# Row maxima over pairs of key chunks, a fifth probability buffer and a longer lag in a causal attention and mixture kernel

## The chip, the cores and the metric

The kernel runs as one program on one core of a Trainium2 chip. The metric is the device time of one execution in microseconds (us). TensorE is called PE here, VectorE DVE, ScalarE ACT, GpSimd POOL and SyncE SP, as in the profile.

## What is computed

Per batch row (2 of them, 2048 tokens, 512 features) one transformer layer: an adaptively modulated layer norm, causal attention with 16 query heads of 32 features over 4 key heads and rotary positions, an output projection, and then a soft mixture of 16 experts. Cut to the part that the change touches:

```python
q = q * cos + rotate_half(q) * sin
k = k * cos + rotate_half(k) * sin
qg = q.reshape(b, t, HKV, G, D)
attn = jnp.einsum('bikgd,bjkd->bkgij', qg, k) * scale
attn = jnp.where(causal, attn, jnp.finfo(dt).min)
p = jax.nn.softmax(attn.astype(jnp.float32), axis=-1).astype(dt)
out = jnp.einsum('bkgij,bjkd->bikgd', p, v).reshape(b, t, H * D)
return out @ Wo
```

## The kernel before, in words

Each batch row goes through four phases, which all five engines end together (`end_phase`): layer norm and transposes; projections and attention; output projection and second layer norm; the mixture. The change lies in the second phase.

Queries and keys are held as pairs of float16 numbers, a high and a low part, stacked over 96 partitions (`q_stack`, `k_stack`), so that one matmul gives a product of nearly float32 precision. The softmax takes each row's maximum off before the exponential, and the maximum enters the product as a 97th row of the stacks. So the maxima of a head must be known before its scores are computed for good.

Attention works head by head; a head's scores are 20 units (`UNITS`, k = 0 to 19), of keys by 512 queries: twelve of 1024 columns, four of 896 and four of 384 (the last two kinds lie on the diagonal). 320 units u make a batch row. PE's order is written out by hand (`attend`, L1616): at step u it computes the scores of unit u+2 (`scores`, L1575), then the row products for the maxima of the head two further on (`score_rows`, L1542), then the values of unit u-2 (`values`, L1594), where 2 is `LAG`.

A unit's path is this: `scores` into two PSUM banks; ACT's exponential (L819) into `p32`, which has four buffers; POOL or DVE takes off the bfloat16 high part (a view of the upper halves of the same numbers) and leaves the rest in `p_lo` (POOL L667, DVE L1186; which of the two is in `ON_POOL`: 14 units of a head on POOL, 6 on DVE); `values` multiplies both parts with the value stack, 65 columns at a time, into PSUM bank 4, which ACT empties (L808). The exponential of u waits for the values of u-4 (its buffer).

The maxima of a head are 40 row products (`MAX_UNITS`: 16 blocks of 128 queries by their chunks of 512 keys), two at each step: PE writes one of three PSUM banks in a ring (5, 6, 7; `maxima_ring`), DVE takes its maximum over the row (`take_maximum`, L1164). PE waits for a bank until DVE is through with the third product before (`ring_free`). At the end of a head DVE makes the row of negative maxima, PE turns it, ACT copies it (L796), and SP moves it into `q_stack`. Heads 0 and 1 get their maxima ahead of attention; so heads 0 to 13 carry the row products of the head two further on, and 14 and 15 carry none. In heads 4, 8 and 12 DVE also splits the finished outputs of four heads (`split_outputs`, L1205 and L1208), and PE and ACT turn them (L1562, L801). POOL normalises each finished head (L652, L655).

SP loads half of what the third phase needs ahead of the loop over heads, as one 2 MB load of the residual input (`x_st`).

Of the kernel before, what the change touches and what calls it, by code (L numbers as in the profile page):

```python
# [21 lines left out]
P = 128  # L22
# [12 lines left out]
LAG = 2  # L35
# [35 lines left out]
MAX_UNITS = [(i, p) for i in range(NT) for p in range(i // 4 + 1)]  # L71
NA = len(MAX_UNITS)

AHEAD = 2
UT = H * NU
ON_POOL = [(u % 10 not in (2, 5, 8) if u < (H - AHEAD) * NU else u % 5 in (1, 3)) for u in range(UT)]
# [32 lines left out]

NM = (H - AHEAD) * NA  # L110
ROW_STEP = 1
# [51 lines left out]
def program(nc, x, wq, bq, wk, bk, wv, bv, wo, gamma, beta, mu, scale, w1, b1, w2, b2, cond, wmod, cos_tab, sin_tab, out):  # L163
    mu_dram = nc.dram_tensor("mu_scratch", [P, E, 2 * KT * S], FP16, kind="Internal").ap()
    l_dram = nc.dram_tensor("logits_scratch", [E, S, T], F32, kind="Internal").ap()
    qk_dram = nc.dram_tensor("qk_scratch", [HKV + 1, 2, P, T], FP16, kind="Internal").ap()
    x1_dram = nc.dram_tensor("x1_scratch", [B, T, D], F32, kind="Internal").ap()
    keep = ExitStack()
    with keep:
# [3 lines left out]
        def sem(name):  # L173
# [9 lines left out]
        mask_kq = sb("mask_kq", [P, P], BF16)  # L183
        onesf = sb("onesf", [P, P], F32)
# [70 lines left out]
        neg_max = sb("neg_max", [P, NT], FP16, ctx)  # L255
        max_t = sb("max_t", [NT, P], FP16, ctx)
# [11 lines left out]
        p_hi = p32[:, :, :].bitcast(BF16)[:, :, 1:4 * BANK:2]  # L268
# [48 lines left out]
        ld_c, ld_small, ld_wmod, ld_mu, ld_x, ld_w, ld_xr, ld_parts, st_parts = (  # L317
            sem(n) for n in ("ld_c", "ld_small", "ld_wmod", "ld_mu", "ld_x", "ld_w", "ld_xr", "ld_parts", "st_parts"))
# [19 lines left out]
            sem(n) for n in ("pj_ps", "pj_sb", "pj_sum", "pj_hi", "pj_lo"))  # L338
        first_ps, first_max = sem("first_ps"), sem("first_max")
# [63 lines left out]
        def _(sp):  # L403
# [30 lines left out]
            with sp.Fori(0, B) as b:  # L434
# [28 lines left out]
                for n, (blk, c) in enumerate(PROJ):  # L463
# [8 lines left out]
                    before = (blk, c, m)  # L472
                    if n + 1 == N_FIRST - 2:
                        stack_chunk(*before)
                        before = None
# [3 lines left out]
                load(x_st, x[b].rearrange("(t p) d -> p t d", p=P), ld_xr)  # L479
# [12 lines left out]
                end_phase(sp, b, 1)  # L492

# [86 lines left out]
        def _(pool):  # L580
# [28 lines left out]
            pool.tensor_copy(pick_b2[:, :], pick_f[:, :]).then_inc(consts, 1)  # L609

# [8 lines left out]
            with pool.Fori(0, B) as b:  # L619
# [25 lines left out]

                def normalise(n):
# [11 lines left out]
                def attend():  # L658
                    for u in range(UT):
# [3 lines left out]
                        if ON_POOL[u]:  # L663
# [3 lines left out]
                            pool.tensor_tensor(p_lo[:, u % 4, 0:w], p32[:, u % 4, 0:w], p_hi[:, u % 4, 0:w],  # L667
# [5 lines left out]
                for n in range(NPJ):  # L673
                    add_turned(n + 1)
                    low_halves(n)
                attend()
                end_phase(pool, b, 1)
                pool.wait_ge(ld_xr, (b + 1) * 16)
                settle(pool)

                def residual(t):

                    pool.wait_ge(y_done, b * NT + t + 1)
# [50 lines left out]
        def _(act):  # L734
# [26 lines left out]
            with act.Fori(0, B) as b:  # L761
# [28 lines left out]

                def maxima_row(r, bank):
# [19 lines left out]
                def attend():  # L811
                    for u in range(UT):
# [6 lines left out]
                        act.activation(p32[:, u % 4, 0:w], scores_of(u, w), ACT.Exp, scale=SM_SCALE).then_inc(exp_done, 1)  # L819
                        for kind, i in (ITEMS_AT[u - 1] if u else []):  # L820
                            if kind == "row":
                                maxima_row(i, RING_BANK[kind, i])
                            elif kind == "turn":
                                outputs_quarter(i // 4, i % 4, RING_BANK[kind, i])
                    evacuate(H - 1, 3)

                for n in range(NPJ):
                    high_halves(n)
# [163 lines left out]
        def _(dve):  # L992
# [106 lines left out]
            with dve.Fori(0, B) as b:  # L1099
# [59 lines left out]
                def take_maximum(w):  # L1159

                    i, p = MAX_UNITS[w % NA]
# [14 lines left out]
                def attend():  # L1176
                    for u in range(UT):
# [4 lines left out]
                        if not ON_POOL[u]:  # L1182

                            w = width(UNITS[k][1])
                            dve.wait_ge(exp_done, b * UT + u + 3)
                            dve.tensor_tensor(p_lo[:, u % 4, 0:w], p32[:, u % 4, 0:w], p_hi[:, u % 4, 0:w],  # L1186
                                              ALU.subtract).then_inc(lo_dve, 1)
                        for kind, i in ITEMS_AT[u]:
                            if kind == "unit":
# [268 lines left out]
        def _(pe):  # L1458
# [44 lines left out]
            pe.sem_inc(pv_done, 4)  # L1503
            late_r, last_r = pe.alloc_register("late"), pe.alloc_register("last")
            with pe.Fori(0, B) as b:
# [45 lines left out]

                def maxima_row(r, bank):
# [12 lines left out]
                def ring_free(item):  # L1565

                    held = RING_HELD[item]
                    if held and held[0] == "unit":
                        pe.wait_ge(a_max, b * NM + held[1] + 1)
                    elif held and held[0] == "row":  # L1570
# [23 lines left out]
                def values(u):  # L1594
# [11 lines left out]
                    for kt, q0 in tiles:  # L1606
                        for qt in range(q0 // P, 4):

                            for part in (p_hi, p_lo):
                                mm = pe.matmul(ps[:, 4, qt * VW:(qt + 1) * VW], part[:, u % 4, at:at + P], v_stack[:, g, kt, :],  # L1610
                                               start=(kt == 0 and qt == 0 and part is p_hi),
                                               stop=(kt == 4 * j + 3 and part is p_lo), skip_group_check=True)
# [3 lines left out]
                def attend():  # L1616

                    pe.wait_ge(first_max, (b + 1) * (AHEAD * NF) + 2)
# [229 lines left out]
```

## Time and profile before

| | us |
|---|---|
| median of 3 runs (lowest, highest) | 2985.59 (2984.69, 2986.59) |
| the profiled execution | 2987.28 |
| its span in the trace | 2985.5 |
| PE, DVE, ACT, POOL busy in the span | 2483.4, 1865.8, 1278.8, 1336.3 |

The profile's busy times are sums over the span, and the phases have different limits: attention runs from about 289 to 805 us in the first batch row and from 1719 to 2235 in the second. Matmuls overlap and their ends are modelled, so that PE reads as busier than its work is. Windows below are cut at the first exponential of a head, so that their length is the head's period. In the page's slices the granted clock of PE is at its upper level in most of attention.

### The profile page before, as it was taken

To read this page: it belongs to the slowest core of one execution; us is meant where nothing else is said; L and a number is where in the kernel's file an instruction comes from. 1 tells how busy PE (TensorE), PEld (TensorE's weight loads), DVE (VectorE), ACT (ScalarE), POOL (GpSimd) and SP (SyncE) were. 2 spreads that over 40 slices of the span, in tenths; PEclk is the share of its full clock that TensorE was granted. 3 is DMA by queue.
4 is the path that set the end of the run, shared out by engine and by line. 5 is a ranking of instruction groups with operands and counts; after the bars stand their busy time and mean duration, and the time that the engine had idled before them with its cause. 6 is when DMAs were issued, how large, how long until landed. Compare 5 with 4: busy or idle time off the path is not lost.

```text
span 2985.5 us, 57990 instructions
## 1 busy us (share of the span) xinstructions
PE 2483.4 (83%) x20992; PEld 1424.3 (48%) x21016; DVE 1865.8 (62%) x2802; ACT 1278.8 (43%) x1834; POOL 1336.3 (45%) x880
## 2 busy tenths in 40 slices
PE   6578888888735999999966888888874499999998
PEld 3434555555512555554433355555552255555544
DVE  3548999999685333333636789899977633333363
ACT  1131656655625444443212265656562534444321
POOL 0035888888662000004732489888875300000374
PEclk9579999999876999999987999999997599999999
DMA  4222000000010122223432210000001022221343
GB/s 172 95 94 91 14 13 18 7 2 2 5 64 31 65 75 75 74 75 99 150 117 88 75 48 13 13 13 2 2 2 67 13 80 75 75 75 68 93 137 114
DMA packets 110845, 178.32 MB, mean 60 GB/s; under 512 B 15813, under 2 KB 61894, under 8 KB 108774
## 3 DMA queue, kind: packets, MB, share of 16 engines
q1 hardware_dynamic: 110278, 170.38, 17.4%
q8 instruction: 178, 2.92, 0.4%
q10 hardware_dynamic: 288, 4.19, 0.3%
q14 instruction: 101, 0.83, 0.1%
HBM read 109.39 MB, written 65.01 MB: 58 GB/s over the span
## 4 chain that ended last, share of the span: by engine, by line
PE 47%; POOL 25%; issue 15%; DVE 7%; ACT 2%; DMA 1%; DVEq 1%; POOLq 0%; SPq 0%; ACTq 0%
POOL p_lo L667 19%; PE ps L1704 11%; PE ps L1727 11%; PE ps L1768 4%; PE ps L1771 4%; PE ps L1769 4%; PE ps L1717 2%; PE ps L1537 2%; PE ps L1677 1%; PE ps L1474 1%; POOL xf L690 1%; PE ps L1745 1%; PE ps L1546 1%; POOL cos L652 1%; PE ps L1751 1%
## 5 line engine op out<-in xcount | busy, mean ns | idle before, releaser
L667 POOL TENSOR_TENSOR p_lo<-p 128x1024 f16<-128x1024 f32 (+2 forms) x424 | 777.1, 1855 | 172.8 <-ACT p L819 171.2
L819 ACT ACTIVATE p<-ps 128x1024 f32<-128x1024 f32 (+2 forms) x640 | 569.5, 895 | 334.3 <-PE ps L1610 330.9
L1164 DVE TENSOR_REDUCE row_max<-ps 128x1 f32<-128x512 f32 (+2 forms) x1120 | 610.2, 599 | 76.2 <-PE ps L1549 44.8
L727 POOL TENSOR_TENSOR o_th<-o_th,token_max 128x512 f32<-128x512 f32 x128 | 189.2, 1504 | 932.1 <-ACT token_max L964 838.1
L1546 PE MATMUL ps<-k_stack,q_stack 96*128 96x512 f16 (+3 forms) x1280 | 391.9, 358 | 88.9 <-DVE row_max L1164 67.9
L1610 PE MATMUL ps<-v_stack,p 128*128 128x65 f16 x4352 | 365.4, 197 | 48.1 <-POOL p_lo L667 46.9
L1588 PE MATMUL ps<-q_stack,k_stack 97*128 97x512 f16 (+3 forms) x1280 | 373.2, 362 | 35.5 <-ACT p L819 30.2
L1610 PEld LDWEIGHTS ps<-v_stack,p 128*128 128x128 bf16 x4352 | 316.5, 100 | 106.0 <-POOL p_lo L667 65.1
L1610 PE MATMUL ps<-v_stack,p_lo 128*128 128x65 f16 x4352 | 364.0, 197 | 0.0
L1704 PE MATMUL ps<-xn_th,mu_ring 128*128 128x512 f16 x1024 | 327.2, 387 | 11.9 <-ACT o_th L914 7.6
L1186 DVE TENSOR_TENSOR p_lo<-p 128x1024 f16<-128x1024 f32 (+1 forms) x216 | 313.8, 1458 | 29.5 <-ACT p L819 29.5
L1354 DVE TENSOR_REDUCE half_max<-l_st 128x1 f32<-128x1024 f32 x64 | 78.1, 1220 | 398.0 <-ACT l_st L909 398.0
L1727 PE MATMUL ps<-xln_h,o_tl 128*128 128x512 f16 x1024 | 320.2, 379 | 0.0
L1610 PEld LDWEIGHTS ps<-v_stack,p_lo 128*128 128x128 f16 x4352 | 302.9, 100 | 21.6 <-issue 4.0
L1546 PEld LDWEIGHTS ps<-k_stack,q_stack 96*128 96x128 f16 x1280 | 121.6, 99 | 268.5 <-DVE row_max L1164 152.8
L1424 DVE TENSOR_TENSOR o_tl<-o_th 128x512 f16<-128x512 f32 x128 | 162.5, 1281 | 93.8 <-ACT o_th L944 84.0
L1704 PE MATMUL ps<-xn_tl,mu_ring 128*128 128x512 f16 x512 | 198.1, 387 | 0.0
L1727 PE MATMUL ps<-xln_l,o_tl 128*128 128x512 f16 x512 | 194.1, 379 | 0.0
L1769 PE MATMUL ps<-so_l,o_th 128*128 128x512 f16 x512 | 193.9, 379 | 0.0
L1768 PE MATMUL ps<-so_h,o_th 128*128 128x512 f16 x512 | 193.7, 378 | 0.0
L1771 PE MATMUL ps<-so_h,o_tl 128*128 128x512 f16 x512 | 192.9, 377 | 0.0
L944 ACT ACTIVATE o_th<-o_th 128x512 f32<-128x512 f32 x128 | 79.0, 628 | 231.4 <-POOL o_th L727 231.4
(234 smaller groups left out, 4066.2 us busy)
## 6 DMA issues: line engine op xcount, KB each, us to landing
logits_scratch<-l_st SPq DMA_DIRECT2D x64, 512.0 KB, 4.3
o_th<-logits_scratch SPq DMA_DIRECT2D x128, 256.0 KB, 3.0
w_sb<-in_L_ffn_W_dram SPq DMA_DIRECT2D x64, 256.0 KB, 2.8
q_stack<-qk_scratch SPq DMA_DIRECT2D x96, 128.0 KB, 2.8
qk_scratch<-o_tl SPq DMA_DIRECT2D x40, 256.0 KB, 2.2
mu_ring<-mu_scratch SPq DMA_DIRECT2D x32, 256.0 KB, 4.9
x_scratch<-xf SPq DMA_DIRECT2D x32, 256.0 KB, 2.0
xn_th<-x_scratch SPq DMA_DIRECT2D x8, 1024.0 KB, 8.5
```

What stands on the lines that cost most here:

```text
L667: pool.tensor_tensor(p_lo[:, u % 4, 0:w], p32[:, u % 4, 0:w], p_hi[:, u % 4, 0:w], ALU.subtract).then_inc(lo_pool, 1)
L819: act.activation(p32[:, u % 4, 0:w], scores_of(u, w), ACT.Exp, scale=SM_SCALE).then_inc(exp_done, 1)
L1164: dve.reduce_max(row_max[:, (w // NA + AHEAD) % 2, i, p:p + 1], ps[:, RING_BANK["unit", w], 0:cols], AX.X).then_inc(a_max, 1)
L1186: dve.tensor_tensor(p_lo[:, u % 4, 0:w], p32[:, u % 4, 0:w], p_hi[:, u % 4, 0:w], ALU.subtract).then_inc(lo_dve, 1)
L1546: mm = pe.matmul(ps[:, bank, 0:w], q_stack[0:SROWS, g % 2, h, i * P:(i + 1) * P], k_stack[0:SROWS, g, p * BANK:p * BANK + w], start=True, ...
L1588: mm = pe.matmul(ps[:, bank, col:col + QC - q0], k_stack[:, g, kt * P:(kt + 1) * P], q_stack[:, g % 2, h, j * QC + q0:(j + 1) * QC], start ...
L1610: mm = pe.matmul(ps[:, 4, qt * VW:(qt + 1) * VW], part[:, u % 4, at:at + P], v_stack[:, g, kt, :], start=(kt == 0 and qt == 0 and part is ...
L1704: mm = pe.matmul(ps[:, q, :], mu_ring[:, t % 3, left, k, :], right[:, k, q * BANK:(q + 1) * BANK], start=(m == 0), stop=(m == 3 * KT - 1))
L1727: mm = pe.matmul(ps[:, 6, :], num_t[:, r, left, a, :], (xln_h, xln_l)[right][:, a, :], start=(a == 0 and left == right), stop=(a == NT - 1 ...
L1768: pe.matmul(ps[:, t % NB, :], c_hi[:, r, at], so_h[:, e, :], start=(e == 0), stop=False)
L1769: pe.matmul(ps[:, t % NB, :], c_hi[:, r, at], so_l[:, e, :], start=False, stop=False)
L1771: pe.matmul(ps[:, t % NB, :], c_lo[:, r, at], so_h[:, e, :], start=False, stop=(e == E - 1))
```

## The change

Three things at once.

1. Where two neighbouring chunks of 512 keys both count for a block of queries, their maximum is taken over the pair. From max(a, b) = a + relu(b - a), PE computes the product with the first chunk, and with the difference of the two chunks of keys (`score_gains`); ACT takes relu of that into `gain` (L875, three buffers); DVE adds the first product and takes the row maximum in one custom operation (L1258). 40 row products become 16 single ones (6 of 512 columns, 2 of 384, 4 of 256, 4 of 128) and 12 pairs; the products on PE stay 40, two of them 128 columns wider, with two masks more. The differences of the keys are made by POOL and ACT while the keys are projected, stored to memory and loaded as a stack by 12 DMAs. ACT's `gain_of` stands behind the exponential one unit after its product.
2. `LAG` goes from 2 to 3 and the probability buffers from four to five (`UR`); the fifth lies in `x_t`. The exponential of u waits for the values of u-5.
3. DVE takes 7 of a head's 20 low parts (three of 1024 columns, two of 896, two of 384; 5632 columns, where it was 5376), POOL 13; where a maximum is due at the same step, DVE's low part is cut in two, with that maximum between the halves.

Beside it the residual input is loaded in two halves, the second after the phase.

```diff
-LAG = 2
+LAG = 3
+UR = 5
-MAX_UNITS = [(i, p) for i in range(NT) for p in range(i // 4 + 1)]
+def max_units():
+
+    units = []
+    for i in range(NT):
+        paired = [p for p in (0, 2) if p + 1 <= i // 4 and (p + 1 < i // 4 or i % 4 >= 2)]
+        for p in range(i // 4 + 1):
+            if p in paired:
+                units.append((i, p, True))
+            elif p - 1 not in paired:
+                units.append((i, p, False))
+    return units
+MAX_COST = [BANK if pair else min((i + 1) * P - p * BANK, BANK) + P // 2 for i, p, pair in MAX_UNITS]
+MAX_STEP = [sum(MAX_COST[:m]) * NU // sum(MAX_COST) for m in range(NA)]
-ON_POOL = [(u % 10 not in (2, 5, 8) if u < (H - AHEAD) * NU else u % 5 in (1, 3)) for u in range(UT)]
+ON_POOL = [(u % 20 not in (1, 4, 7, 10, 13, 16, 19) if u < (H - AHEAD) * NU else u % 5 in (1, 3)) for u in range(UT)]
...
-            at[u] += [("unit", n * NA + m) for m in range(k * NA // NU, (k + 1) * NA // NU)]
+            at[u] += [("diff", n * NQ + PAIRS_BEFORE[m]) for m in range(NA) if MAX_STEP[m] == k + 1 and MAX_UNITS[m][2]]
+            at[u] += [("unit", n * NA + m) for m in range(NA) if MAX_STEP[m] == k]
...
                 stack_chunk(*before)
-                load(x_st, x[b].rearrange("(t p) d -> p t d", p=P), ld_xr)
+                sp.wait_ge(st_kd, (b + 1) * 32)
+                settle(sp)
+                sp.wait_ge(pj_sb, (b + 1) * NPJ)
+                settle(sp)
+                for pair in range(2):
+                    for row, part in enumerate((0, 0, 1)):
+                        src = kd_dram[pair, part].rearrange("(h p) t -> p h t", p=DH)
+                        load(d_stack[pair][0][row * DH:(row + 1) * DH], src[:, 0:3], ld_kd)
+                        load(d_stack[pair][1][row * DH:(row + 1) * DH], src[:, 3:4], ld_kd)
+                load(x_st[:, 0:HT], x[b, 0:HT * P].rearrange("(t p) d -> p t d", p=P), ld_xr[0])
...
                 end_phase(sp, b, 1)
+                load(x_st[:, HT:NT], x[b, HT * P:T].rearrange("(t p) d -> p t d", p=P), ld_xr[1])
...
+                def difference(r):
+                    t0, t1 = (turned[:, T_SLOT[2 * r + a]] for a in range(2))
+                    pool.wait_ge(pj_sum, b * NCK + 2 * r + 2)
+                    pool.tensor_tensor(t1[:, 512:1024], t1[:, 0:512], t0[:, 0:512], ALU.subtract).then_inc(kd_sum, 1)
...
+                def gain_of(d, bank):
+                    act.wait_ge(a_diff, b * NDIFF + d + 1)
+                    if d >= 3:
+                        act.wait_ge(a_max, b * NM + pair_unit(d - 3) + 1)
+                    act.activation(gain[:, d % 3, :], ps[:, bank, :], ACT.Relu).then_inc(a_gain, 1)
...
+                    if pair:
+                        d = w // NA * NQ + PAIRS_BEFORE[w % NA]
+                        dve.wait_ge(a_gain, b * NDIFF + d + 1)
+                        settle(dve)
+                        dve.tensor_tensor_reduce(gain[:, d % 3, :], ps[:, RING_BANK["unit", w], :], gain[:, d % 3, :], 1.0, -3e38, ALU.add, ALU.max,
+                                                 row_max[:, (w // NA + AHEAD) % 2, i, p:p + 1]).then_inc(a_max, 1)
+                        return
...
-                            dve.tensor_tensor(p_lo[:, u % 4, 0:w], p32[:, u % 4, 0:w], p_hi[:, u % 4, 0:w],
-                                              ALU.subtract).then_inc(lo_dve, 1)
+                            for a, i in enumerate(takes[0:1] + [None]):
+                                low = dve.tensor_tensor(p_lo_r[u % UR][:, cuts[a]:cuts[a + 1] if takes else w],
+                                                        p32_r[u % UR][:, cuts[a]:cuts[a + 1] if takes else w],
+                                                        p_hi_r[u % UR][:, cuts[a]:cuts[a + 1] if takes else w], ALU.subtract)
+                                if i is not None:
+                                    take_maximum(i)
+                            low.then_inc(lo_dve, 1)
...
+                def score_gains(g, h, i, p, bank):
+                    three, one = d_stack[p // 2]
+                    keys = three[:, g] if g < 3 else one[:, 0]
+                    diagonal = p + 1 == i // 4
+                    mm = pe.matmul(ps[:, bank, :], q_stack[0:SROWS, g % 2, h, i * P:(i + 1) * P], keys, start=True, stop=not diagonal)
+                    if diagonal:
+                        for a in range(i % 4, 4):
+                            mm = pe.matmul(ps[:, bank, a * P:(a + 1) * P], identb[:, :], (mask_qk if a == i % 4 else mask_all)[:, :],
+                                           start=False, stop=(a == 3))
+                    return mm
```

The order of instructions shows three of these places; rows that read `REGISTER_ALU` or `ISA` alone are waits.

On DVE, in head 0, the low part of a unit and the maxima around it, before (L1186 is the low part, L1164 a row maximum):

```order
L1185 REGISTER_ALU
L1186 TENSOR_TENSOR p_lo<-p 128x384
L1163 REGISTER_ALU
L1164 TENSOR_REDUCE row_max<-ps 128x1
L1163 REGISTER_ALU
L1164 TENSOR_REDUCE row_max<-ps 128x1
```

and in the change (L1289 is the low part, L1258 the custom operation, whose second row writes the maximum):

```order
L1287 REGISTER_ALU
L1289 TENSOR_TENSOR p_lo<-p 128x512
L1253 REGISTER_ALU
L1261 TENSOR_REDUCE row_max<-ps 128x1
L1289 TENSOR_TENSOR p_lo<-p 128x512
L1253 REGISTER_ALU
L1256 REGISTER_ALU
L1258 ISA gain,row_max<-ps,gain 128x512
L1258 ISA row_max 128x1
```

A pair takes two rows and a second wait (L1256, for ACT's gain) where there were two reductions with a wait each, and a maximum stands between the halves of the low part.

On ACT, in the same head, the exponentials (L905) and the gains (L875) of the change; before it the exponentials stood one behind the other:

```order
L902 REGISTER_ALU
L905 ACTIVATE p<-ps 128x384
L872 REGISTER_ALU
L874 REGISTER_ALU
L875 ACTIVATE gain<-ps 128x512
L872 REGISTER_ALU
L874 REGISTER_ALU
L875 ACTIVATE gain<-ps 128x512
L891 REGISTER_ALU
L894 ACTIVATE sin<-ps 128x260
L905 ACTIVATE p<-ps 128x1024
```

The gains of one unit's products stand between its successor's exponential and the next; the next exponential is behind them.

On SP, ahead of the loop over heads, where before the load of `x_st` (here `xn_tl`) came right after the last store of a chunk:

```order
L448 DMA qk_scratch<-o_tl 128x2x512
L527 ISA
L529 REGISTER_ALU
L448 DMA w_l<-kd_scratch 32x3x512
L448 DMA w_h<-kd_scratch 32x512
```

The stack of differences (`w_l`, `w_h`, and for the second pair of chunks `sin`, `x_t`) is loaded here by twelve DMAs, and the residual input behind them.

## Rows read from the trace of the kernel before

**Rows 1.** Busy time by stretch: head 3 (ordinary), head 4 (splits), head 14.
```profile
core 0: us, PE busy (x) PEld busy (x) DVE busy (x) ACT busy (x) POOL busy (x), PEclk, DMA share, GB/s
383.00:414.20 31.20, 27.32 (x389) 17.84 (x387) 29.52 (x49) 19.04 (x26) 27.87 (x17) 1.00 0.06 18
414.20:453.10 38.90, 32.18 (x416) 20.74 (x413) 35.84 (x52) 22.55 (x29) 29.04 (x16) 0.91 0.05 12
752.20:779.80 27.60, 21.02 (x336) 14.96 (x332) 18.48 (x19) 18.45 (x25) 18.08 (x11) 0.94 0.01 2
```

**Rows 2.** Who waited for whom in that ordinary head: total us, times, longest.
```profile
ACT p L819 <- PE ps L1610: 11.7, 16, 1.9
PEld ps L1546 <- DVE row_max L1164: 5.1, 8, 1.0
...
PEld ps L1610 <- POOL p_lo L667: 1.8, 2, 1.1
```

**Rows 3.** Groups by shape on DVE in that head: busy us, mean ns.
```profile
L1164 DVE TENSOR_REDUCE row_max<-ps 128x1 f32<-128x512 f32 x28 | 18.0, 678 | 0.3 <-PE ps L1546 0.2
L1186 DVE TENSOR_TENSOR p_lo<-p 128x1024 f16<-128x1024 f32 x4 | 6.3, 1564 | 0.0
...
L1164 DVE TENSOR_REDUCE row_max<-ps 128x1 f32<-128x384 f32 x4 | 2.2, 552 | 1.2 <-PE ps L1549 1.2
```

**Rows 4.** Groups by shape on DVE in the mixture phase.
```profile
L1373 DVE TENSOR_TENSOR o_tl<-ps,o_tl 128x512 f16<-128x512 f32 x64 | 42.6, 685 | 67.4 <-ACT o_tl L919 67.4
...
L1380 DVE RECIPROCAL rden<-den_sum 128x1 f32<-128x1 f32 x16 | 2.6, 164 | 0.6
```

**Rows 5.** Groups by shape on POOL in the ordinary head.
```profile
L667 POOL TENSOR_TENSOR p_lo<-p 128x1024 f16<-128x1024 f32 x8 | 17.1, 2153 | 3.2 <-ACT p L819 3.2
L667 POOL TENSOR_TENSOR p_lo<-p 128x896 f16<-128x896 f32 x3 | 5.0, 1678 | 0.1
L667 POOL TENSOR_TENSOR p_lo<-p 128x384 f16<-128x384 f32 x4 | 5.0, 1246 | 0.0
```

**Rows 6.** Groups by shape on ACT, from the first head into the mixture.
```profile
L919 ACT ACTIVATE o_tl<-ps 128x512 f16<-128x512 f32 x64 | 36.5, 596 | 50.6 <-PE ps L1717 50.6
```

**Rows 7.** PE in order of time, packed steps of the ordinary head (start, us), values left out.
```profile
391.40 0.59 PE L1588 MATMUL ps<-q_stack,k_stack 97*128 97x512 f16 x2
391.83 0.59 PE L1546 MATMUL ps<-k_stack,q_stack 96*128 96x512 f16 x2
...
392.33 0.19 PE L1610 MATMUL ps<-v_stack,p 128*128 128x65 f16 x1
392.36 0.19 PE L1610 MATMUL ps<-v_stack,p_lo 128*128 128x65 f16 x1
...
392.82 0.60 PE L1588 MATMUL ps<-q_stack,k_stack 97*128 97x512 f16 x2
```

**Rows 8.** ACT in order of time, an exponential in the same steps.
```profile
393.07 1.02 ACT L819 ACTIVATE p<-ps 128x1024 f32<-128x1024 f32 x1 [0.39 <-PE ps L1610]
```

**Rows 9.** POOL, then ACT, in order of time about unit 10 of head 14.
```profile
763.99 4.73 POOL L667 TENSOR_TENSOR p_lo<-p 128x1024 f16<-128x1024 f32 x2
...
768.08 0.92 ACT L819 ACTIVATE p<-ps 128x896 f32<-128x896 f32 x1 [4.22 <-PE ps L1610]
```

**Rows 10.** SP's issues in order of time around the first head.
```profile
291.30 0.39 SPq L405 DMA_DIRECT2D xn_tl<-in_L_attn_x_dram  x1
...
316.93 1.27 SPq L405 DMA_DIRECT2D q_stack<-qk_scratch  x3
```

**Rows 11.** DMA issues from 170 to 300 us: count, KB each, median us to landing.
```profile
q_stack<-qk_scratch SPq DMA_DIRECT2D x24, 128.0 KB, 3.0
xn_tl<-in_L_attn_x_dram SPq DMA_DIRECT2D x1, 2048.0 KB, 8.2
```

**Rows 12.** PE in order of time: step 4 of head 0 begins its row products.
```profile
297.20 0.54 PE L1546 MATMUL ps<-k_stack,q_stack 96*128 96x512 f16 x2
```

**Rows 13.** POOL groups by shape from 819 to 875 us, the residual addition.
```profile
L684 POOL TENSOR_TENSOR xf<-xn_th,xn_tl 128x512 f32<-128x512 f32 x16 | 19.8, 1237 | 14.1 <-DVE xn_th L1238 14.1
```

More of the change, by code:

```diff
@@ L110, with pair_unit @@
 NM = (H - AHEAD) * NA
+NDIFF = (H - AHEAD) * NQ
+PAIR_UNITS = [m for m in range(NA) if MAX_UNITS[m][2]]
+def pair_unit(d):
+    return d // NQ * NA + PAIR_UNITS[d % NQ]
 ROW_STEP = 1
@@ L183, in program @@
         mask_kq = sb("mask_kq", [P, P], BF16)
+        mask_all = sb("mask_all", [P, P], BF16)
         onesf = sb("onesf", [P, P], F32)
@@ L255, in program @@
         neg_max = sb("neg_max", [P, NT], FP16, ctx)
+        gain = sb("gain", [P, 3, BANK], FP16, ctx)
         max_t = sb("max_t", [NT, P], FP16, ctx)
@@ L266, in program @@
         o_h, o_l = (w_h[:, 2 * part:2 * part + 2, :].rearrange("p k n -> p (k n)")[:, 0:T].rearrange("p (t n) -> p t n", t=NT) for part in range(2))
-        p_hi = p32[:, :, :].bitcast(BF16)[:, :, 1:4 * BANK:2]
+        spare = x_t[:, :, :].rearrange("p k t -> p (k t)")[:, 5 * 2 * BANK:8 * 2 * BANK]
+        p32_r = [p32[:, r] for r in range(4)] + [spare[:, 0:4 * BANK].bitcast(F32)]
+        p_lo_r = [p_lo[:, r] for r in range(4)] + [spare[:, 4 * BANK:6 * BANK].bitcast(FP16)]
+        p_hi_r = [p.bitcast(BF16)[:, 1:4 * BANK:2] for p in p32_r]
+        w_h_rest = w_h[:, 0:2, :].rearrange("p k n -> p (k n)")[0:SROWS, T:T + BANK]
+        w_l_rest = w_l[:, :, :].rearrange("p k n -> p (k n)")[0:SROWS, 2 * T:2 * T + 3 * BANK]
+        x_t_rest = x_t[:, :, :].rearrange("p k t -> p (k t)").bitcast(FP16)[0:SROWS, 0:BANK]
+        sin_rest = sin.bitcast(FP16)[0:SROWS, 0:3 * BANK]
+        d_stack = [(three.rearrange("p (h t) -> p h t", h=3), one.rearrange("p (h t) -> p h t", h=1))
+                   for three, one in ((w_l_rest, w_h_rest), (sin_rest, x_t_rest))]
+        d_halves = o_tl[:, 0, :].rearrange("p (r a n) -> p r a n", r=2, a=2)
         ctx.close()
@@ L472, in _ @@
                     before = (blk, c, m)
+                    if blk == KB and c % 2:
+                        sp.wait_ge(kd_lo, b * 2 + c // 2 + 1)
+                        settle(sp)
+                        load(kd_dram[c // 2].rearrange("a p t -> p a t"), d_halves[:, c // 2], st_kd)
                     if n + 1 == N_FIRST - 2:
@@ L1181, in attend @@
                         n, k = divmod(u, NU)
-                        if not ON_POOL[u]:
+                        takes = [i for kind, i in ITEMS_AT[u] if kind == "unit"]
+                        if ON_POOL[u]:
+                            for i in takes:
+                                take_maximum(i)
+                        else:
                             w = width(UNITS[k][1])
+                            cuts = (0, 2 * P, w) if w < BANK else (0, BANK, w)
                             dve.wait_ge(exp_done, b * UT + u + 3)
-                            dve.tensor_tensor(p_lo[:, u % 4, 0:w], p32[:, u % 4, 0:w], p_hi[:, u % 4, 0:w],
-                                              ALU.subtract).then_inc(lo_dve, 1)
-                        for kind, i in ITEMS_AT[u]:
-                            if kind == "unit":
+                            for a, i in enumerate(takes[0:1] + [None]):
[3 more added lines that the diff above has]
+                                if i is not None:
+                                    take_maximum(i)
+                            low.then_inc(lo_dve, 1)
+                            for i in takes[1:]:
                                 take_maximum(i)
@@ L1569, in ring_free @@
                         pe.wait_ge(a_max, b * NM + held[1] + 1)
+                    elif held and held[0] == "diff":
+                        pe.wait_ge(a_gain, b * NDIFF + held[1] + 1)
                     elif held and held[0] == "row":
@@ L1607, in values @@
                         for qt in range(q0 // P, 4):
[L1609 to L1612, printed above, removed]
+                            for part in (p_hi_r[u % UR], p_lo_r[u % UR]):
+                                mm = pe.matmul(ps[:, 4, qt * VW:(qt + 1) * VW], part[:, at:at + P], v_stack[:, g, kt, :],
+                                               start=(kt == 0 and qt == 0 and part is p_hi_r[u % UR]),
+                                               stop=(kt == 4 * j + 3 and part is p_lo_r[u % UR]), skip_group_check=True)
                             at += P
```

51 lines of the change are left out of this document (41 added, 10 removed).

## The prediction

> **What bounds the kernel now.** I read the busy time by stretch first, cut at the heads. An ordinary head takes 31.2 us, and DVE is busy in 29.52 of them [rows 1]: it is the engine nearest its limit, with POOL at 27.87, PE at 27.32 and ACT at 19.04 behind it. The reader is to see that DVE's share of the whole span, 1865.8 of 2985.5 us or 62%, hides this. Then the waits of that head: PE's row products stand 5.1 us for a bank that DVE has not read [rows 2], and 11.7 us of ACT's idle time ends on PE. PE reads too full: its value matmuls last 0.19 us each, but begin 0.03 us apart [rows 7]. Where nothing waits, a step of 1024 columns goes from 391.40 to 392.82, 1.42 us, of which ACT needs 1.02 and idles 0.39 [rows 7, 8]. So the head is a chain of steps that PE and ACT could run faster than DVE lets them. The period exceeds the fullest engine's busy time by 31.2 - 29.52 = 1.7 us; I keep that figure as the price of engines waiting for each other. In a head with splits it is 38.9 - 35.84 = 3.1 us [rows 1].
>
> **DVE.** Gone from a head are 24 reductions: 22 of 512 columns at 18.0/28 = 0.643 us and two of 384 at 2.2/4 = 0.55 [rows 3], together 15.2 us. In their place come 12 custom operations. No row shows one. Nearest is a subtraction of a float16 tile in SBUF from 512 columns of PSUM, 0.685 us, and for the second row, which writes one column, the reciprocal of one column, 0.164 [rows 4]: 0.85 us, 10.2 us for 12. From below, 0.643 as if it were only the reduction (7.7 us); from above, two passes of a reduction and the small row, 2 x 0.643 + 0.164 = 1.45 us (17.4 us). I take 0.85, since the subtraction has the same operands. A gain below 0.643 is excluded by the same 512 columns. The low parts grow by 256 columns, 1.564 x 256/1024 = 0.4 us, and seven cuts add an instruction each; between nothing and 0.164 [rows 4] I take 0.16, 1.1 us. Sum: 29.5 - 15.2 + 10.2 + 0.4 + 1.1 = 26.0 us, with bounds of 23.5 and 33.2.
>
> The Trainium skill (VectorE: DVE Perf Modes, The TRN2 errata) gives 120 cycles ahead of a PSUM operation and 58 ahead of one in SBUF, at 0.96 GHz; my estimate from it is 0.66 + 0.06 = 0.72 us for a pair, and DVE at 24.4 us. It would leave the sum as it is, as DVE is then not the limit.
>
> **POOL.** Its low parts become 9 of 1024, 2 of 896 and 2 of 384 columns instead of 8, 3 and 3: + 2.15 - 1.68 - 1.25 = -0.8 us [rows 5], so 27.1. Normalising stays.
>
> **ACT.** Twelve gains of 512 columns, at 0.596 us [rows 6]: 19.04 + 7.15 = 26.2 us. That they use Relu costs no table load: the order of ACT's instructions has the same 38 loads in both kernels.
>
> Against this part speaks a rule of the Trainium skill (ScalarE: Activation LUTs, Rules for kernel authors): relu belongs on VectorE, which it puts at up to three times faster per element. By it, as an estimate, the gains would cost DVE 12 x 0.2 = 2.4 us, and a head 28.4 + 1.7 = 30.1. The rows here do not bear that out for PSUM: ACT passes 512 columns in 0.596 us, DVE in 0.643 or 0.685.
>
> **PE.** Still 40 row products; 256 more columns and two masks of 128 more, which at 0.43 us per 1024 columns (391.40 to 391.83 [rows 7]) is 0.2 us a head: 27.5 as the trace counts it, less in truth.
>
> **An ordinary head.** The four engines now stand at PE 27.5 (overstated), POOL 27.1, ACT 26.2, DVE 26.0. I take POOL as the limit, and leave the 1.7 us on it, 28.8, though the deeper buffers should lower it: engines so near each other wait more often. As a check: 31.2 less PE's 5.1 us for DVE is 26.1; a gain fits into ACT's idle 0.39 of a packed step but for 0.596 - 0.39 = 0.2 us, 12 times 2.5: 28.6. I take 28.7, a gain of 2.5 us in each of the 11 ordinary heads among heads 0 to 13: 27.5 us.
>
> **Heads 4, 8 and 12.** DVE falls by the same 3.5 us to 32.3, PE stands at 32.4 [rows 1]. With the 3.1 us on top, 35.5 instead of 38.9: 3.4 us three times, 10.2. POOL's normalising moves one step later and the split does not; I cost it at nothing, since the split is still two steps behind it; without that cover DVE would stand for up to a step, 1.4 us, in each of the three.
>
> **Heads 14 and 15.** No row products, so only the lag and the fifth buffer count. ACT idles 4.22 us for values that wait for two low parts on POOL, 4.73 us [rows 9]. The spare unit is worth about one step, 1.2 us, of such a stall; I take 2.5 us for both heads, between 0 and 2 x 4.2.
>
> **What is added around the loop.** Twelve DMAs are issued ahead of the first pair. SP was free at 291.30, takes 1.27/3 = 0.42 us per issue [rows 10], so the last goes out at 296.4 and lands 3.0 us later [rows 11], at 299.4. PE wants the stack at step 4 of head 0, at 297.2 [rows 12]: 2.2 us of waiting. The row of maxima of head 1 is queued behind these and the halved residual load; its reader is a head away. The four differences on POOL and the two copies on ACT fall among the first four key chunks, where PE's projections set the pace; I cost them at nothing; were POOL to set it, four additions of 1.24 us [rows 13] would be 5.0 us. The second half of the residual load needs some 4 of the 8.2 us of the whole [rows 11], and eight additions of 1.24 us come before its first use [rows 13]: hidden.
>
> **Sum.** 27.5 + 10.2 + 2.5 - 2.2 = 38 us per batch row, 76 for both. From the profiled execution's 2987.3 that gives 2911; the median of the runs lies 1.7 below the profiled one. I say 2912.
>
> **Rivals.**
> - *The custom operation takes two passes* (1.45 us, the upper bound). DVE then needs 33.2 us, and a head 34.9: 3.7 us more, in 14 heads, less 0.3 us for the rest, twice: 3090. It decides from 1.14 us per pair on, where 12 pairs cost the 13.7 us that the rest of DVE's change saves. For it: an operation with two inputs and a running maximum, which no row shows; against it: with two inputs, one of them in PSUM, the subtraction passes 512 columns in 0.685 us, one pass [rows 4]. Chance 0.13.
> - *ACT becomes the limit.* A gain stands in front of the next exponential, and waits itself for PE's product and for DVE to be through with the third pair before. Of ACT's 0.39 us idle time some is only the way of a signal; if 0.16 of it is usable, a gain adds 0.44 us, and a head takes 26.1 + 5.3 = 31.4: no gain, 2987. Halfway, at 30.0 us, the 14 heads give 1.2 us each and the time is 2953. For it: the order on ACT; against it: products precede their gains by a step. Chance 0.20, of which a quarter within the noise.
> - *The waits go too.* With DVE no longer late, three banks and five buffers suffice, and a head falls to POOL's 27.1: 4.1 us in 11 heads, 6 in the three with splits, 63 us per batch row: 2861. Against it: three engines would have to work without a gap, and POOL's 1024 columns take 2.15 us where 896 take 1.68 [rows 5], so they are disturbed. Chance 0.17.
>
> **How the numbers follow.** The forecast has 0.50, from 2890 to 2940 by its own terms. The range reaches down to the third rival and up to the second's end, 2857 to 2984; it leaves out the first and little else. A measurement tells 0.2%, about 6 us, from no change. Faster: 0.50 + 0.17 + 0.15 = 0.82; within 0.2%: 0.05; slower: 0.13.
>
> **What would show it.** Right: a head of 28.7 us, pairs of 0.85 us or less, DVE busy below 27 of it, PE's waits for DVE gone, POOL or ACT fullest. Wrong: pairs above 1.14 us; PE waiting for ACT's gains or for exponentials behind them; a wait of much more than 2 us for the key differences in head 0; DVE waiting for ACT at the pairs.

## The result, and the profile after

The changed kernel takes 3055.36 us (median of 4 runs, 3053.72 to 3056.38); the kernel before, run beside it on the same chip, 2985.14 (2981.46 to 2986.59). The ratio is 1.0237, with a 95% interval of 1.0219 to 1.0254: it is slower by 2.4%, where 2912 us were forecast. The span of the profiled execution grew from 2985.5 to 3051.9 us at about the same mean clock (0.914 and 0.916), and these 66 us lie in attention: from the first exponential of a batch row to the start of its last it is 547.8 us in the first row and 550.3 in the second, where it was 516.0 and 515.9.

Busy time by stretch of the change: the ordinary head 3, head 4 with splits, head 14 (beside [rows 1]).

```profile
core 0: us, PE busy (x) PEld busy (x) DVE busy (x) ACT busy (x) POOL busy (x), PEclk, DMA share, GB/s
391.20:425.10 33.90, 28.25 (x392) 17.95 (x390) 32.07 (x57) 24.86 (x38) 26.54 (x15) 1.00 0.05 14
425.10:466.50 41.40, 32.87 (x422) 21.43 (x420) 34.97 (x59) 28.24 (x41) 26.49 (x15) 0.92 0.04 12
784.80:811.90 27.10, 22.60 (x334) 15.32 (x332) 20.53 (x20) 19.00 (x26) 18.30 (x10) 0.87 0.01 2
```

An ordinary head takes 33.9 us instead of 31.2, and DVE, which was to fall from 29.52 to 26.0, is busy for 32.07. ACT and POOL are busy for less than the prediction gave them (24.86 against 26.2 us, 26.54 against 27.1), PE, whose busy time reads too full, for 0.75 us more (28.25 against 27.5). So it is DVE that has to be explained. Its groups by shape in that head are these (beside [rows 3]):

```profile
L1289 DVE TENSOR_TENSOR p_lo<-p 128x512 f16<-128x512 f32 x7 | 10.9, 1556 | 0.0
L1258 DVE CUSTOM_DVE_ANT_0 gain<-ps,gain 128x512 f16<-128x512 f32 x13 | 8.8, 686 | 2.2 <-PE ps L1652 2.1
L1261 DVE TENSOR_REDUCE row_max<-ps 128x1 f32<-128x512 f32 x6 | 4.1, 681 | 0.0
L1289 DVE TENSOR_TENSOR p_lo<-p 128x256 f16<-128x256 f32 x1 | 2.1, 2074 | 0.0
...
L1289 DVE TENSOR_TENSOR p_lo<-p 128x128 f16<-128x128 f32 x1 | 1.5, 1455 | 0.0
...
L1258 DVE DVE_READ_ACCUMULATOR2_ANT row_max<- 128x1 f32 x12 | 1.0, 81 | 0.0
L1289 DVE TENSOR_TENSOR p_lo<-p 128x384 f16<-128x384 f32 x1 | 0.7, 708 | 0.0
L1289 DVE TENSOR_TENSOR x_t<-x_t 128x512 f16<-128x512 f32 x1 | 0.7, 677 | 0.0
```

The custom operation is cheap: 686 ns. The low parts are not. A half of 512 columns lasts 1556 ns on average, as long as 1024 columns did before [rows 3]; 256 columns last 2074 ns; and one of 512 columns lasts 677 ns. The time does not follow the size. In the mean of nine ordinary heads all low parts on DVE (`p_lo` and, in the fifth buffer, `x_t`) come to 18.2 us, 14 pieces a head; before they were 8.4 us, six a head.

What it does follow is seen in DVE and POOL in order of time, side by side. First DVE:

```profile
392.51 1.52 DVE L1289 TENSOR_TENSOR x_t<-x_t 128x128 f16<-128x128 f32 x1
393.95 0.20 DVE L1267 TENSOR_REDUCE neg_max<-row_max 128x16 f16<-128x64 f32 x1
394.08 1.07 DVE L1261 TENSOR_REDUCE row_max<-ps 128x1 f32<-128x128 f32 x3
395.08 2.07 DVE L1289 TENSOR_TENSOR p_lo<-p 128x256 f16<-128x256 f32 x1
397.07 0.68 DVE L1261 TENSOR_REDUCE row_max<-ps 128x1 f32<-128x512 f32 x1
397.67 1.46 DVE L1289 TENSOR_TENSOR p_lo<-p 128x128 f16<-128x128 f32 x1
399.05 1.47 DVE L1261 TENSOR_REDUCE row_max<-ps 128x1 f32<-128x512 f32 x3
```

and POOL in the same microseconds:

```profile
392.20 1.68 POOL L737 TENSOR_TENSOR p_lo<-p 128x896 f16<-128x896 f32 x1 [1.38 <-ACT p L905]
394.98 1.89 POOL L737 TENSOR_TENSOR p_lo<-p 128x1024 f16<-128x1024 f32 x1 [1.10 <-ACT p L905]
397.09 1.89 POOL L737 TENSOR_TENSOR p_lo<-p 128x1024 f16<-128x1024 f32 x1 [0.22 <-ACT p L905]
```

POOL's instruction ends at 393.88, DVE's 128 columns at 394.03. POOL's next ends at 396.87, DVE's 256 columns at 397.15; the third ends at 398.98, DVE's 128 columns at 399.13. A low part that DVE begins while POOL's own subtraction runs is finished only after the end of that subtraction, and by its own size after: 0.15 us for 128 columns, 0.28 for 256. Over all records of both kernels the distances are 148 ns (128 columns), 281 (256), 414 (384), 548 (512), 948 (896) and 1081 (1024), within 5 ns for nine in ten of each. Of 440 low parts of this kernel 304 met a running instruction of POOL; before, 154 of 216 did. In this kernel those that met none lasted 280, 421, 546, 682, 1079 and 1224 ns. The same holds the other way round: POOL's 1024 columns last 1.89 us, up to 2.40 us where a half of 512 columns on DVE was there first, and in the kernel before up to 2.88 us behind 1024 columns on DVE. The rows of before held a trace of it: the 1564 ns of [rows 3] and the 2153 and 1246 ns of [rows 5] are means over instructions that waited and others that did not.

The waits that follow from it, in the same head (beside [rows 2]; total us, times, longest):

```profile
PEld ps L1652 <- DVE row_max L1261: 4.4, 6, 1.4
PEld ps L1663 <- DVE row_max L1258: 2.4, 2, 1.2
...
PE ps L1663 <- DVE row_max L1258: 1.9, 2, 1.1
ACT gain L875 <- DVE row_max L1258: 1.3, 1, 1.3
```

PE still waits for DVE's maxima, though twelve of them are gone, and ACT now waits for them too.

### The profile page after: what moved, and what is told of

Read it like the earlier page. It is cut to its first block, busy times and chain, and to the rows that moved or that the text cites. A ratio compares the mean times of both kernels' runs of the same rounds, so it can differ in the third digit from the quotient of the medians.

```text
span 3051.9 us, 59733 instructions
## 1 busy us (share of the span) xinstructions
PE 2508.4 (82%) x21072; PEld 1425.1 (47%) x21072; DVE 1913.3 (63%) x3026; ACT 1442.3 (47%) x2174; POOL 1306.7 (43%) x861
## 4 chain that ended last, share of the span: by engine, by line
PE 51%; POOL 18%; issue 16%; DVE 9%; ACT 3%; DMA 2%; DVEq 1%; SPq 1%; POOLq 0%; ACTq 0%
POOL p_lo L737 12%; PE ps L1831 11%; PE ps L1854 11%; PE ps L1895 4%; PE ps L1898 4%; PE ps L1896 4%; PE ps L1652 2%; PE ps L1844 2%; PE ps L1643 1%; PE ps L1708 1%; PE ps L1730 1%; POOL x_t L737 1%; DVE row_max L1261 1%; PE ps L1804 1%; POOL xf L765 1%
## 5 line engine op out<-in xcount | busy, mean ns | idle before, releaser
L737 POOL TENSOR_TENSOR p_lo<-p 128x1024 f16<-128x1024 f32 (+2 forms) x340 | 630.9, 1865 | 227.9 <-ACT p L905 227.8
L905 ACT ACTIVATE p<-ps 128x1024 f32<-128x1024 f32 (+2 forms) x512 | 464.9, 909 | 160.9 <-PE ps L1730 152.1
L1289 DVE TENSOR_TENSOR p_lo<-p 128x512 f16<-128x512 f32 (+4 forms) x312 | 454.6, 1459 | 10.4 <-ACT p L905 10.4
L1652 PE MATMUL ps<-k_stack,q_stack 96*128 96x512 f16 (+3 forms) x944 | 297.2, 351 | 85.0 <-DVE row_max L1261 65.4
L1730 PE MATMUL ps<-v_stack,p 128*128 128x65 f16 x3520 | 289.9, 196 | 13.9 <-POOL p_lo L737 13.3
L1730 PE MATMUL ps<-v_stack,p_lo 128*128 128x65 f16 x3520 | 288.6, 196 | 0.0
L1258 DVE CUSTOM_DVE_ANT_0 gain<-ps,gain 128x512 f16<-128x512 f32 x336 | 227.0, 686 | 66.7 <-PE ps L1652 57.6
L1730 PEld LDWEIGHTS ps<-v_stack,p_lo 128*128 128x128 f16 x3520 | 240.4, 99 | 35.5 <-issue 5.1
L875 ACT ACTIVATE gain<-ps 128x512 f16<-128x512 f32 x336 | 200.6, 605 | 76.5 <-PE ps L1666 31.4
L1261 DVE TENSOR_REDUCE row_max<-ps 128x1 f32<-128x128 f32 x448 | 214.1, 496 | 32.7 <-PE ps L1655 20.9
```

What stands on the lines that cost most here:

```text
L737: pool.tensor_tensor(p_lo_r[u % UR][:, 0:w], p32_r[u % UR][:, 0:w], p_hi_r[u % UR][:, 0:w], ALU.subtract).then_inc(lo_pool, 1)
L905: act.activation(p32_r[u % UR][:, 0:w], scores_of(u, w), ACT.Exp, scale=SM_SCALE).then_inc(exp_done, 1)
L1289: low = dve.tensor_tensor(p_lo_r[u % UR][:, cuts[a]:cuts[a + 1] if takes else w], p32_r[u % UR][:, cuts[a]:cuts[a + 1] if takes else w], p ...
L1652: mm = pe.matmul(ps[:, bank, 0:w], q_stack[0:SROWS, g % 2, h, i * P:(i + 1) * P], k_stack[0:SROWS, g, p * BANK:p * BANK + w], start=True, ...
L1730: mm = pe.matmul(ps[:, 4, qt * VW:(qt + 1) * VW], part[:, at:at + P], v_stack[:, g, kt, :], start=(kt == 0 and qt == 0 and part is p_hi_r[ ...
```

## The experiments

Theory A: the slowdown is DVE's low parts. Each waits for the end of POOL's running instruction, so that a cut buys a second wait; the pairs and the lag by themselves gain. Its rivals laid the loss on the pairs (two waits at each maximum, ACT's gains), on the longer lag, or on the maximum between the halves. All times below are medians, beside the kernel before on the same chip; times of attention heads are from the profiled run.

**The change without the cuts.** The low part in one piece, and its maxima behind it:

```diff
-for a, i in enumerate(takes[0:1] + [None]):
-    low = dve.tensor_tensor(...cuts[a]:cuts[a + 1]...)
-    if i is not None:
-        take_maximum(i)
-low.then_inc(lo_dve, 1)
-for i in takes[1:]:
+dve.tensor_tensor(p_lo_r[u % UR][:, 0:w], ..., ALU.subtract).then_inc(lo_dve, 1)
+for i in takes:
     take_maximum(i)
```

> The change, with VectorE's low part in one piece again and the maxima behind it. Theory A (a low part on VectorE that begins while GpSimd works on its own begins in truth only when GpSimd's ends, whatever its size, so a cut buys a second such wait): VectorE's low parts of an ordinary head fall from 18 us to 10 to 12 us, the head from 33.8 to 29 to 30.5 us, the time to 2920 to 2975 us. Theory B (the head is set by ScalarE's gains in front of the exponentials and by the three banks): the head stays at 33 us or more and the time above 3030 us.

Measured: 2967.19 us, ratio 0.995 (0.9934 to 0.9967). The ordinary head falls from 33.9 to 30.7 us (0.2 above what A expected), DVE's low parts from 18.2 to 11.6 us a head, from 571 to 401 us over the kernel. Against the change's 3055.36 the cuts cost 88 us, more than the whole slowdown.

**The cuts alone**, put into the kernel before (six low parts of a head in halves, with a maximum between):

```diff
+for a, i in enumerate(takes[0:1] + [None]):
+    at = slice(cuts[a], cuts[a + 1] if takes else w)
+    low = dve.tensor_tensor(p_lo[:, u % 4, at], p32[:, u % 4, at], p_hi[:, u % 4, at], ALU.subtract)
+    if i is not None:
+        take_maximum(i)
+low.then_inc(lo_dve, 1)
```

> The kernel before, with only VectorE's low parts cut in two around the first maximum of their step. Theory A: six cuts a head add a wait of about 1 us each on the engine that sets the head, 31.1 us becomes 36 to 38 us, the time 3080 to 3180 us. Theory B: a cut costs no more than an instruction's fixed part, 0.1 us, so 6 x 0.1 x 28 heads, 2990 to 3010 us.

Measured: 3073.45 us, ratio 1.0295 (1.0278 to 1.0313), 7 us below the low end of what A expected. The ordinary head, at 34.1 us, also lies below the expected 36 to 38. Busy time of its head 3:

```profile
393.10:427.20 34.10, 28.21 (x389) 17.86 (x387) 33.93 (x55) 19.12 (x25) 27.57 (x17) 1.00 0.04 14
```

DVE has no gap left, 33.93 of 34.10 us: without any pair and without the lag, the cuts alone make the slow head.

**The pairs alone**: lag 2, four buffers, the division of before (14 low parts of a head on POOL, 6 on DVE), no cuts.

```diff
-LAG = 3
-UR = 5
+LAG = 2
+UR = 4
-ON_POOL = [(u % 20 not in (1, 4, 7, 10, 13, 16, 19) if ...
+ON_POOL = [(u % 10 not in (2, 5, 8) if ...
```

> The change with the pairs alone: lag 2, four buffers, the old division of low parts between GpSimd and VectorE, no cuts. Theory A: VectorE loses 15.2 us of reductions a head and gets 12 pairs of about 0.69 us, the head falls to 28.5 to 30 us, the time to 2910 to 2965 us. Theory B: the gains and the ring hold the head at 33 us or more, 3030 us or above.

Measured: 2952.05 us, ratio 0.9886 (0.9869 to 0.9902). The pairs gain 1.1%. Busy time of its head 2:

```profile
354.10:384.60 30.50, 27.25 (x391) 18.22 (x389) 24.84 (x49) 24.71 (x37) 28.16 (x17) 1.00 0.03 10
```

DVE fell by 4.7 us, to 24.84, below the forecast of 26.0; but the head only from 31.2 to 30.5, where the prediction had 28.7 for the whole change and A 28.5 to 30 here. POOL is now the fullest.

**The lag and the fifth buffer alone**: 40 single maxima, the old division, no cuts.

```diff
-    paired = [p for p in (0, 2) if p + 1 <= i // 4 and ...]
+    paired = []
-MAX_STEP = [sum(MAX_COST[:m]) * NU // sum(MAX_COST) for m in range(NA)]
+MAX_STEP = [m * NU // NA for m in range(NA)]
```

> The change with the lag and the fifth buffer alone: no pairs (40 single maxima, two a step), old division, no cuts; the key differences are still made and loaded, and the residual input is loaded in halves. Theory A: VectorE is as full as before, so the head stays within 0.5 us of 31.1 us and the time between 2965 and 2995 us. A third theory (the later values and outputs are what costs the 2.7 us a head): 3030 us or more.

Measured: 2964.85 us, ratio 0.9932 (0.9916 to 0.9949). The ordinary head stays at 31.4 us; most of the gain lies in the heads with splits, 35.9 us in the first batch row and 36.7 to 37.3 in the second, instead of 38.9 to 40.4.

**The halves back to back.** As the change, but the maximum behind both halves, to see whether the instruction between them lets POOL in:

```diff
-for a, i in enumerate(takes[0:1] + [None]):
+for a in range(2 if takes else 1):
     low = dve.tensor_tensor(...)
-    if i is not None:
-        take_maximum(i)
 low.then_inc(lo_dve, 1)
-for i in takes[1:]:
+for i in takes:
     take_maximum(i)
```

> The change with both halves of VectorE's low part one behind the other and the maxima behind both. Theory A1 (GpSimd's waiting operation gets in between any two operations of VectorE, so each piece waits for one of GpSimd's): as the change itself, low parts of 16 to 19 us a head, 3030 to 3060 us. Theory A2 (what lets GpSimd in between is the stretch in which VectorE reads a maximum from PSUM): as with the whole low part, 10 to 13 us a head, 2955 to 2990 us.

Measured: 3061.08 us, ratio 1.0258 (1.0241 to 1.0275). The maximum in between does not matter for the time, and POOL gets in between two halves that follow each other directly: the second half of an 896-column unit, alone 0.55 us, waited for it in 54 of 56 cases, that of a 1024-column unit in 48 of 84. This run differs from the uncut kernel above by the cut alone, and takes 94 us more. The time is 1 us above what theory A1 expected. The low parts are not as it had them: they come to 14.9 us a head, below its 16 to 19 and above A2's 10 to 13, and DVE is busy for 29.06 of the 33.70 us of head 2. Instead PE waits longer for the maxima, which now stand behind both halves (4.4 us in the change's head 3):

```profile
PEld ps L1649 <- DVE row_max L1261: 7.0, 4, 2.4
```

**One input instead of two.** As the change, cuts kept; DVE's subtraction is replaced by a copy of the float32 tile to float16. DVE's low parts are then not those of the reference.

```diff
-low = dve.tensor_tensor(p_lo_r[...], p32_r[...], p_hi_r[...], ALU.subtract)
+low = dve.tensor_copy(p_lo_r[...], p32_r[...])
```

> The change, cuts included, with the subtraction of VectorE's low parts replaced by a copy of the same columns (float32 to float16), which reads one tile of SBUF instead of two; the low parts that VectorE makes are then not those of the reference. Theory A (the wait is for the SBUF inputs that GpSimd and VectorE share, and only an operation with two SBUF inputs needs them): no copy waits for GpSimd, 512 columns take 0.4 to 0.75 us each time, GpSimd's low parts of 1024 columns all take 1.89 us, the head falls from 33.8 to 28 to 30.5 us, the time to 2890 to 2965 us. Rival (VectorE waits for GpSimd whatever it reads in SBUF, or for the order of the buffers): low parts as long as before, 3030 us or more.

Measured: 2978.38 us, ratio 0.9976 (0.9967 to 0.9986), outside what A expected. DVE and then POOL in order of time:

```profile
357.67 1.46 DVE L1289 CAST x_t<-x_t 128x128 f16<-128x128 f32 x1
...
360.17 2.01 DVE L1289 CAST p_lo<-p 128x256 f16<-128x256 f32 x1
...
365.34 0.41 DVE L1289 CAST x_t<-x_t 128x512 f16<-128x512 f32 x1
```

```profile
357.37 1.68 POOL L737 TENSOR_TENSOR p_lo<-p 128x896 f16<-128x896 f32 x1 [1.38 <-ACT p L905]
```

128 columns wait for POOL's end at 359.05 and last 1.46 us; 512 columns with POOL idle last 0.41. The copies wait as the subtractions do: 512 columns end 282 ns after POOL's instruction, 1024 after 548 ns, half of a subtraction's distances. So they pass two columns where a subtraction passes one; that fits a kernel 77 us faster than the change, but no run separates it as the reason. The form of theory A in which only two inputs make DVE wait fell. What was left: two inputs, or one at that double rate (A), or any read of SBUF (the rival).

**One input at one column at a time.** As the change, cuts kept; from the second head of each batch row DVE's subtraction is replaced by a row maximum over the same columns of the float32 tile, written into one column. DVE's low parts are left out there.

```diff
-low = dve.tensor_tensor(p_lo_r[...], p32_r[...], p_hi_r[...], ALU.subtract)
+low = dve.reduce_max(p_lo_r[u % UR][:, a:a + 1], p32_r[u % UR][:, at], AX.X)
```

> The change with its cuts kept. From the second head of each batch row on, VectorE's subtraction is replaced by a row maximum over the same columns of the float32 tile in SBUF, written into one column of the low part: VectorE's low parts are left out there. It reads one tile in SBUF, as the copy of e6 does, but should not run at two columns per cycle. Theory A as e6 left it (VectorE waits for the end of GpSimd's running instruction when it takes two inputs from SBUF, or one at two columns per cycle; else it runs beside it): 512 columns take 0.55 to 0.65 us wherever they fall, and none of them is longer while GpSimd runs; the 14 pieces of a head take about 7 us instead of 18.3, GpSimd's 1024 columns are not stretched, an ordinary head takes 28 to 30 us and the time is 2880 to 2955 us. Rival R (every read of SBUF by VectorE waits for GpSimd, whatever the instruction): 512 columns take 1.2 us or more on average, a piece that starts beside a running GpSimd instruction ends about 0.5 us after that one's end, a head takes 31 to 33 us and the time is 2975 to 3010 us.

Measured: 2878.51 us, ratio 0.9635 (0.9618 to 0.9652), 177 us below the change with as many instructions on each engine. DVE's groups in its head 3, then POOL's:

```profile
L1258 DVE CUSTOM_DVE_ANT_0 gain<-ps,gain 128x512 f16<-128x512 f32 x13 | 8.9, 689 | 4.1 <-PE ps L1654 4.0
L1293 DVE TENSOR_REDUCE p_lo<-p 128x1 f16<-128x512 f32 x7 | 4.8, 680 | 0.0
```

```profile
L737 POOL TENSOR_TENSOR p_lo<-p 128x1024 f16<-128x1024 f32 x7 | 13.2, 1894 | 3.2 <-ACT p L905 3.2
...
L737 POOL TENSOR_TENSOR p_lo<-p 128x384 f16<-128x384 f32 x2 | 1.7, 828 | 0.0
```

All 208 pieces of 512 columns lasted 672 to 686 ns, 202 of them beside a running instruction of POOL, and POOL's 1024 columns took 1.89 us in the ordinary heads. (In the heads with splits POOL still waits for the split's copy and subtraction of 2048 columns on DVE.) That the reduction writes one column, and not 512, is not the reason: the custom operation writes 512 columns to SBUF and does not wait either, 674 to 694 ns over all 336 of the change. A expected 0.55 to 0.65 us for the piece, about 7 us for the pieces of a head (8.1 measured) and 2880 us as the lower end of the time, and is off by some hundredths, by 1.1 and by 1.5 us; the head, at 28.1 us, and the missing waits are as A has them. In an ordinary head this run is the change with each of these instructions at its own length: 28.1 us where 28.7 was forecast.

**Pairs and lag, no cuts, the old division** of 14 and 6:

```diff
-ON_POOL = [(u % 20 not in (1, 4, 7, 10, 13, 16, 19) if ...
+ON_POOL = [(u % 10 not in (2, 5, 8) if ...
```

> The change without the cuts and with the old division (VectorE 6, GpSimd 14 of 20), so pairs, lag 3 and five buffers. Theory A puts the new limit of an ordinary head at the time in which one of the two engines holds the shared inputs: 8 x 1.89 + 3 x 1.68 + 3 x 0.82 + 2.35 for normalising on GpSimd, and 4 x 1.08 + 0.95 + 0.41 on VectorE, 30.7 us, which the lag does not change: head 30.3 to 31 us, 2935 to 2960 us. Rival (what holds the pairs back is the wait of values for low parts, which the lag relieves): head below 29.5 us, 2925 us or less.

Measured: 2947.90 us, ratio 0.9874 (0.9858 to 0.9891): the fastest kernel that does all the work. It is not told apart from the pairs alone (0.9869 to 0.9902). Busy time of its head 2, and POOL's groups there:

```profile
351.40:380.90 29.50, 27.94 (x390) 18.17 (x388) 25.29 (x49) 24.38 (x37) 29.25 (x17) 1.00 0.06 18
```

```profile
L737 POOL TENSOR_TENSOR p_lo<-p 128x1024 f16<-128x1024 f32 x7 | 16.0, 2285 | 0.2 <-ACT p L905 0.2
L737 POOL TENSOR_TENSOR x_t<-x_t 128x1024 f16<-128x1024 f32 x2 | 4.8, 2380 | 0.0
L737 POOL TENSOR_TENSOR p_lo<-p 128x384 f16<-128x384 f32 x2 | 3.6, 1804 | 0.0
```

POOL has no gap, 29.25 of 29.50 us, but part of that is waiting inside its instructions. Over the ordinary heads POOL's low parts take 26.4 us a head; the same instructions at their undisturbed lengths (1.89, 1.68 and 0.82 us) would take 22.4. So some 4 us of its busy time, an estimate, are waits for DVE, and neither the busy share nor the view of waits tells them from work. The head was 29.5 us, below the 30.3 to 31 that A expected.

**Eight low parts on DVE**, uncut, 12 on POOL:

```diff
-ON_POOL = [(u % 20 not in (1, 4, 7, 10, 13, 16, 19) if ...
+ON_POOL = [(u % 20 not in (1, 3, 6, 8, 11, 13, 16, 18) if ...
```

> As the whole low part (pairs, lag, five buffers, no cuts), with 8 of 20 low parts on VectorE (k = 1, 3, 6, 8, 11, 13, 16, 18). Theory A: the shared inputs are held 7 x 1.89 + 3 x 1.68 + 2 x 0.82 + 2.35 on GpSimd and 5 x 1.08 + 0.95 + 2 x 0.41 on VectorE, 29.4 us, against 30.3 with seven: head 29.5 to 30.3 us, 2925 to 2955 us. Rival (VectorE's waits grow with each low part that it takes, and it becomes the limit again): head 31 us or more, 2970 us or more.

Measured: 2953.10 us, ratio 0.9896 (0.988 to 0.9913); ordinary heads of 29.4 to 30.0 us, but for the first of each row. With one low part more on DVE it is faster than with seven (2967.19), as A expected, and no faster than with six (2947.90), for which A's sum is longer by 1.2 us. So the number of low parts alone does not order the three; that their place in the head counts too is a guess which no run tests.

## Why the prediction was wrong

- **The step that failed** is DVE's term for the low parts: "+0.4" for 256 columns and 0.16 us for each cut, 1.1 us in all. It priced an instruction by its size, took the mean of [rows 3] for its length, and put the cost of a cut at a fixed part, with no wait. With these terms the low parts of a head were to be 8.4 + 0.4 + 1.1 = 9.9 us; they are 18.2. Their lengths without POOL sum to 7.9 us (8 x 0.68, 2 x 0.42, 2 x 0.28, 2 x 0.55), so 10.3 us are waits, 0.74 us for each of the 14 pieces; in the kernel before, by the same working, 1.9 us of the 8.4 were. The miss of 8.3 us, less 12 x 0.164 = 2.0 us that the pairs came out cheaper, is what takes DVE from 26.0 to 32. The ends of the pieces (above), the uncut kernel (88 us less) and the reduction in their place, which does not wait (177 us less), show the cause.
- **The sum by place.** Measured in the first batch row: the ordinary heads among 0 to 13 +28.7 us, forecast -25.3 with the wait at the start; the three with splits +3.6, forecast -10.2; heads 14 and 15 -0.6, forecast -2.5. That is +32, forecast -38; in the second row it is +28.6, +6.0 and -0.1, +34. With the reduction in place of the low parts the three come to -28.8, -17.5 and -8.7, -55 in all, so that without these waits the forecast gain would have been too small. The last step of its sum also has a slip: 2911 less the 1.7 us by which the median lies below the profiled run is 2909, and not 2912.
- **The second miss, behind it.** Without the cuts a head still takes 29.5 to 30.7 us, not 28.7. DVE falls about as far as forecast (24.84 us with the pairs alone, 26.35 in the uncut change; forecast 26.0), but POOL stands under the same waits. With the pairs alone POOL's low parts would take 22.6 us undisturbed, its normalising 2.3, and DVE's low parts, by the lengths after POOL's end, 4 x 1.081 + 0.948 + 0.414 = 5.7: 30.6 us, and the head takes 30.5. The same sum gives 30.3 for the uncut change (30.7 measured), and 30.6 for the fastest kernel (29.5), so it is a guide, not a bound. That the time which these two engines share is what holds the uncut heads is argued from this sum and from the head of 28.1 us without waits; it is not shown. The prediction saw POOL "disturbed" in the third rival and did not ask by what.
- **The pair** was taken at 0.85 us and costs 0.686; the small row of 81 ns lies beside the next instruction. The rival of two passes, the forecast's only way to a slower kernel, fell: the kernel is slower, but not in that way.
- **ACT** takes 0.605 us for a gain (forecast 0.596), and is the fullest engine of an ordinary head in no run. With the same gains, and without the waits, that head takes 28.1 us, so the second rival, with 30.0 to 31.4, fell too.
- **The start.** PE waits 2.10 us for the key differences in head 0, forecast 2.2:

```profile
298.91 0.56 PE L1663 MATMUL ps<-w_l,q_stack 96*128 96x512 f16 x1 [2.10 <-DMA x_t<-kd_scratch]
```

- **The lag** was put into heads 14 and 15, where the change gains 0.6 us in the first row and 0.1 in the second; by itself the lag gains 20 us over the kernel, 18 of them in the heads with splits. In the kernel with pairs and lag these take 37.6 to 37.8 us, with the pairs alone 35.4 to 36.0, with the lag alone 35.9 to 37.3. Why the two together do worse there stays open.

## What to carry to other kernels

Before a VectorE instruction is cut, moved or made cheaper, look up what GpSimd runs at that moment. If both work on SBUF and the mean of one shape is well above its shortest, that is a sign that they wait for each other; the time between the end of the one and the end of the other, if it is the same for all of a size, confirms it. Then each further instruction can cost a wait of its own, here 0.74 us on average beside 0.57 us of work. As a guide, add such work up over both engines as if they were one; here that came within 1.1 us of the ordinary head of the uncut kernels, and the sum for each engine alone came out too low. What VectorE reduced from PSUM or from one tile in SBUF ran beside GpSimd at its own length.

## What the runs showed of the hardware

- A subtraction on DVE with both inputs in SBUF and one on POOL overlap by little: 512 columns end 548 ns after POOL's instruction, and last 682 ns without it. The Trainium skill (SBUF — State Buffer, Who interferes with whom) has it as an exclusive lock that an instruction holds to its end, for VectorE with two SBUF inputs against a GpSimd instruction that reads SBUF, or in a 2-port mode, whichever engine was first. The runs agree: POOL's 1024 columns go from 1.89 to 2.40 us where 512 columns on DVE were first, and a copy from float32 to float16, which has one input, waits too (282 ns after the end for 512 columns, 421 ns alone).
- A reduction of one SBUF tile does not wait (672 to 686 ns for 512 columns), nor does the custom operation, which reads one tile in SBUF and one in PSUM and writes 512 columns to SBUF (674 to 694 ns over all 336 of the change, beside POOL or not). The same section of the Trainium skill says this of a reduction and of an instruction with at most one SBUF input outside those modes; the two runs agree.
- Two inputs, a running maximum and a result written out pass 512 columns in 0.686 us, hardly more than the 0.678 us of the reduction alone [rows 3].
